# Half of a symmetric score matrix made by turning, two norms moved to VectorE, and all orders made anew

### Which function is being tuned?

```python
# layer 0: attention with 8 heads over (adj | adj.T | eye), then
x = _layernorm(x + attn_out, ln1_g, ln1_b)
ff = jax.nn.relu(x @ W1.T + b1) @ W2.T + b2
x = _layernorm(x + ff, ln2_g, ln2_b)
# layers 1 and 3 (GAT), with h = h @ W
e = leaky(e_left[:, :, None] + e_right[:, None, :])
e = jnp.where(adj == 0, NEG, e); out = softmax(e) @ h       # layer 3: then elu
# layer 2 (relational), h is the normalised hidden state
e_k = leaky(jnp.einsum('bid,bjd->bij', h * a_k[:, 0], h))   # k = 0 .. 3
scores = jnp.where(adj == k + 1, e_k, scores)               # for each k
out = jnp.einsum('bij,bjd->bid', softmax(scores), h)
```

### What does the change do?

TensorE makes three of the four 128x128 blocks of each relation's scores. The picks read the block above the diagonal twice: once with its own adjacency, and once, in the place of the block below, with the adjacency's lower block turned (`adj_turned`, copied over the lower block by VectorE in `relations_back`). TensorE turns the picked block (`rel_back`), and ScalarE applies the leaky slope in three operations, the last one out of PSUM. The norms of the two GAT layers are applied by VectorE as (x - mean) * rstd, with relu moved into ScalarE's copy of the turned rows; GpSimd makes rstd alone for them. The gain and offset of the norm ahead of the feed-forward go into W1 and b1 at the start. The penalty for layer 3 gets a ring of 3. Banks, lags (1 to 11, of which 11 is the store alone) and the orders of all engines are new.

```diff
-    ("gat1_logits", 6, 1), ("rel_scores3", 7, 2), ("tail_turned", 5, 0), ("gat3_probs", 8, 1),
-    ("hidden1", 5, 0), ("hidden0", 5, 1), ("gat3_out", 8, 2), ("gat1_probs", 6, 0), ("ffn_out", 5, 1),
-    ("rel_probs", 7, 2), ("neg_max", 3, 1), ("gat1_out", 6, 0), ("rel_out", 7, 2), ("front_turned", 1, 1),
-    ("adj_both", 1, 2), ("o_turned", 4, 0), ("rel_turned", 6, 2), ("qk", 1, 1), ("v", 1, 2),
-    ("gat3_turned", 7, 0), ("ctx_turned", 4, 0), ("gat3_values", 7, 1), ("attn_out", 4, 2),
-    ("rel_scores0", 6, 0), ("gat1_turned", 5, 2), ("gat3_logits", 7, 1), ("gat1_values", 5, 0),
-    ("rel_scores1", 6, 2), ("rel_scores2", 6, 0),
+    ("hidden0", 6, 2), ("rel_back", 8, 1), ("adj_turned", 7, 0), ("gat3_out", 9, 0), ("gat1_probs", 7, 2),
+    ("ffn_out", 6, 1), ("gat1_out", 7, 2), ("rel_probs", 8, 1), ("neg_max", 4, 0), ("rel_out", 8, 1),
+    ("front_turned", 2, 2), ("adj_both", 2, 0), ("v", 2, 2), ("rel_turned", 7, 1), ("o_turned", 5, 0),
+    ("qk", 2, 1), ("gat3_turned", 8, 0), ("ctx_turned", 5, 2), ("attn_out", 5, 2), ("gat3_values", 8, 0),
+    ("rel_scores0", 7, 1), ("gat3_logits", 8, 0), ("gat1_turned", 6, 2), ("rel_scores1", 7, 1),
+    ("rel_scores2", 7, 0), ("gat1_values", 6, 2), ("tail_turned", 5, 1), ("gat1_logits", 6, 0),
+    ("rel_scores3", 7, 2), ("gat3_probs", 8, 1), ("hidden1", 5, 0),
 )
 NAMES = [name for name, _, _ in USES]
 BANK = {name: b for name, _, b in USES}
 BANKS = 1 + max(BANK.values())
 
 
-FIRST, LAST = 0, 8
+FIRST, LAST = 1, 11
...
-R_R1, R_X1B, R_R2, R_X, R_VALS, R_Y, R_YREL, R_U, R_PR, R_PRT, R_PEN, R_HID = 2, 2, 2, 2, 2, 1, 2, 1, 1, 1, 1, 1
+R_R1, R_X1B, R_R2, R_X, R_VALS, R_Y, R_YREL, R_U, R_PR, R_PRT, R_PEN, R_HID = 2, 2, 2, 2, 2, 1, 2, 1, 1, 1, 3, 1
...
+        def twice(b):
+
+            t = b[:, 0:P]
+            return bass.AP(t.tensor, t.offset, [list(t.ap[0]), [P, 2], [P, 2], [1, P]])
...
+            def rstd(name, g):
+                if g is None:
+                    return
+                v = g.place(2)
+                pool.wait_ge(moments_done[name], g.done(2))
+                if g.has(2):
+                    pool.wait_ge(y_done[name], g.past(2, 2))
+                pool.tensor_scalar(ve_t[name][:, v], mv_t[name][:, v, :, 1], 1.0, EPS, ALU.mult, ALU.add)\
+                    .then_inc(rstd_done[name], 1)
+                pool.wait_ge(rstd_done[name], g.part(2, 1))
+                pool.tensor_tensor(rstd_t[name][:, v], ve_t[name][:, v], minus_half[:], ALU.pow)\
+                    .then_inc(rstd_done[name], 1)
...
-                act.activation(hT_t[name][:, g.place(2)], bank(f"{name}_turned")[:, 0:N], ACT.Identity)\
+                act.activation(hT_t[name][:, g.place(2)], bank(f"{name}_turned")[:, 0:N],
+                               ACT.Relu if name in ON_VECTOR else ACT.Identity)\
...
-                act.activation(x1T[:, g.place(2)], bank("tail_turned")[:, 0:N], ACT.Identity,
-                               scale=ln1g_c[:, 0:1], bias=ln1b_c[:, 0:1]).then_inc(emptied["tail_turned"], 1)
+                act.activation(x1T[:, g.place(2)], bank("tail_turned")[:, 0:N], ACT.Identity)\
+                    .then_inc(emptied["tail_turned"], 1)
...
+                act.wait_ge(filled["rel_back"], g.done())
                 if g.has(1):
                     act.wait_ge(pr_done["rel"], g.past(1, 2))
-                act.activation(e_t["rel"][:], u_t["rel"][:, g.place(R_U)], ACT.Prelu, alpha=SLOPE).then_inc(leaky_done, 1)
+                u, e = u_t["rel"][:, g.place(R_U)], e_t["rel"]
+                act.activation(e[:, 0], u[:, 0], ACT.Prelu, alpha=SLOPE)
+                act.activation(e[:, 1, P:N], u[:, 1, P:N], ACT.Prelu, alpha=SLOPE)
+                act.activation(e[:, 1, 0:P], bank("rel_back")[:, 0:P], ACT.Prelu, alpha=SLOPE).then_inc(leaky_done, 1)
...
-                dve.tensor_copy(w1T[:], s_ps[:, 1].rearrange("p a n -> p (a n)")
-                                .rearrange("p (f n) -> p f n", f=FT))
+
+                dve.tensor_scalar(w1T[:], s_ps[:, 1].rearrange("p a n -> p (a n)")
+                                  .rearrange("p (f n) -> p f n", f=FT), ln1g_c[:, 0:1], None, ALU.mult)
+                folded = e_t["gat1"][:].rearrange("p t n -> p (t n)").rearrange("p (f d) -> p f d", f=FT)
+                dve.tensor_tensor(folded, w1_in[:], ln1b_b[:].rearrange("p (o d) -> p o d", o=1)
+                                  .broadcast_to([P, FT, P]), ALU.mult).then_inc(b1_folded, 1)
+                dve.wait_ge(b1_folded, 1)
+                dve.tensor_reduce(b1_more[:], folded, AX_X, ALU.add).then_inc(b1_folded, 1)
+                dve.wait_ge(b1_folded, 2)
+                dve.tensor_tensor(b1_c[:], b1_c[:], b1_more[:], ALU.add)
...
+            def normalise(name, g):
+
+                if g is None:
+                    return
+                v = g.place(2)
+                dve.wait_ge(rstd_done[name], g.done(2))
+                if g.has(R_Y):
+                    dve.wait_ge(filled[f"{name}_turned"], g.past(R_Y))
+                for t in range(T):
+                    dve.tensor_scalar(y_t[name][:, g.place(R_Y), t], x_t[name][:, g.place(R_X), t],
+                                      mv_t[name][:, v, t, 0:1], rstd_t[name][:, v, t:t + 1],
+                                      ALU.subtract, ALU.mult).then_inc(y_done[name], 1)
+
...
+            def relations_back(g):
+
+                if g is None:
+                    return
+                dve.wait_ge(filled["adj_turned"], g.done())
+                dve.wait_ge(edges_done, g.done())
+                dve.wait_ge(pen_ready[1], g.done())
+                dve.wait_ge(pen_ready[3], g.done())
+                dve.tensor_copy(adj_b[:, g.place(R_ADJ), 1, 0:P], bank("adj_turned")[:, :].bitcast(BF16)[:, 0:P])\
+                    .then_inc(emptied["adj_turned"], 1)
+
...
-                dve.copy_predicated(u_t["rel"][:, g.place(R_U)], rel_is[:, r],
-                                    bank(use)[:, :].rearrange("p (t n) -> p t n", t=T)).then_inc(rel_picked, 1)
+                dve.copy_predicated(u_t["rel"][:, g.place(R_U)].rearrange("p t (c n) -> p t c n", c=T),
+                                    rel_is[:, r].rearrange("p t (c n) -> p t c n", c=T),
+                                    twice(bank(use))).then_inc(rel_picked, 1)
...
+            def adj_turned(g):
+
+                if g is None:
+                    return
+                bank_free("adj_turned", g)
+                pe.wait_ge(adj_kept, g.done())
+                pe.transpose(bank("adj_turned")[:, :].bitcast(BF16)[:, 0:P], adj_b[:, g.place(R_ADJ), 1, 0:P], identb[:])\
+                    .then_inc(filled["adj_turned"], 1)
+
+            def rel_back(g):
+
+                if g is None:
+                    return
+                bank_free("rel_back", g)
+                pe.wait_ge(rel_picked, g.done(RELS))
+                turn(bank("rel_back")[:, 0:P], u_t["rel"][:, g.place(R_U), 1, 0:P]).then_inc(filled["rel_back"], 1)
+
...
-                for t in range(T):
-                    ins = pe.matmul(bank(use)[:, t * N:(t + 1) * N], hTa[:, r, t * P:(t + 1) * P],
-                                    hT_t["rel"][:, g.place(2)], start=True, stop=True)
-                ins.then_inc(rel_filled, 1)
+                h = hT_t["rel"][:, g.place(2)]
+                pe.matmul(bank(use)[:, 0:N], hTa[:, r, 0:P], h, start=True, stop=True)
+                pe.matmul(bank(use)[:, N:N + P], hTa[:, r, P:N], h[:, P:N], start=True, stop=True).then_inc(rel_filled, 1)
...
+                pick(at(7), 0)
+                moments("ln1", at(5))
+                masked_max(3, at(8))
+                max_chunk(at(3), 3)
+                pick(at(7), 1)
+                pick(at(7), 2)
+                max_chunk(at(3), 4)
+                penalty(3, at(6))
+                relation(at(7), 3)
+                penalty(1, at(6))
+                pick(at(7), 3)
+                stats("front", at(1))
+                masked_max(1, at(6))
+                max_chunk(at(3), 5)
+                relations_back(at(6))
+                moments("front", at(1))
+                max_chunk(at(3), 6)
+                max_chunk(at(3), 7)
+                relation(at(6), 0)
+                elu_recip(at(8))
+                picked_max(at(7))
...
             def iteration(at):   # TensorE
+                hidden(at(6), 0)
+                scores_chunk(at(4), 6)
+                rel_back(at(8))
+                adj_turned(at(7))
+                turned_chunk(at(5), 6)
+                scores_chunk(at(4), 7)
+                layer_out("gat3", at(9))
+                probs("gat1", at(7))
+                ffn_out(at(6))
+                layer_out("gat1", at(7))
```

More of the change, by code:

```diff
@@ L825, in beginning @@
             def beginning(at):
-                normalise("front", at(1))
+                normalise("front", at(2))
+                exps(at(5), 5)
+                turned("front", at(2))
+                exps(at(5), 6)
+                exps(at(5), 7)
+                part1(at(2))
```

(213 more changed lines are left out.)

452 lines of the change are left out of this document (109 added, 343 removed).

### Where does the old version spend its time?

How to read it: one execution, slowest core, us unless ns; L and a number is a source line. 1 busy time by engine, 2 the same in 40 slices (tenths; PEclk the granted TensorE clock), 3 DMA queues, 4 the chain that set the end, 5 groups by cost and what they waited for, 6 DMA issues and landing times.

```text
span 872.6 us, 23524 instructions
## 1 busy us (share of the span) xinstructions
PE 806.2 (92%) x6360; PEld 663.2 (76%) x6360; DVE 716.4 (82%) x3093; ACT 728.8 (84%) x1793; POOL 500.4 (57%) x1129
## 2 busy tenths in 40 slices
PE   3688999999999999999999999999999999998663
PEld 2356788888888888888888888888888888776442
DVE  3676899999999999999999999999999998866541
ACT  1256799999999999999999999999999999888642
POOL 2336566666666766666666667666666665444320
PEclk9689999999999999999999999999999999999875
DMA  3542222222232222322222222232222222000000
GB/s 89 135 118 76 80 65 75 62 74 75 79 77 71 81 77 57 80 72 62 75 75 80 73 76 80 65 77 69 75 63 74 75 68 62 8 8 7 8 6 12
DMA packets 91921, 57.63 MB, mean 66 GB/s; under 512 B 10896, under 2 KB 87696, under 8 KB 91792
## 3 DMA queue, kind: packets, MB, share of 16 engines
q1 hardware_dynamic: 90016, 55.29, 23.4%
q10 hardware_dynamic: 1776, 0.85, 0.4%
HBM read 39.07 MB, written 16.78 MB: 64 GB/s over the span
## 4 chain that ended last, share of the span: by engine, by line
PE 84%; issue 5%; DVE 3%; ACT 3%; POOL 2%; DMA 2%; SPq 1%; POOLq 0%; DVEq 0%; ACTq 0%
PE small L1577 13%; PE small L1345 13%; PE small L1603 10%; PE small L1539 6%; PE o_ps L1494 6%; PE small L1527 6%; PE st_ps L1479 6%; PE s_ps L1449 6%; PE st_ps L1477 6%; PE small L1553 4%; PE small L1426 3%; PE small L1436 2%; PE small L1516 2%; DMA bqkv_c<-in_L_gnn_bqkv_dram 1%; PE small L1414 1%
## 5 line engine op out<-in xcount | busy, mean ns | idle before, releaser
L1055 DVE CUSTOM_DVE_ANT_0 masked<-s_ps,pen 128x256 bf16<-128x256 f32 x512 | 189.5, 413 | 5.5 <-PE s_ps L1449 5.4
L701 ACT ACTIVATE pT<-st_ps 128x512 f32<-128x512 f32 x256 | 153.4, 601 | 5.1 <-PE st_ps L1479 4.9
L1577 PE MATMUL small<-hT_rel,hTa 128*128 128x256 f32 x512 | 132.6, 393 | 0.0
L1160 DVE COPY_PREDICATED u_rel<-rel_is,small 128x512 f32<-128x512 uint16 x128 | 93.5, 730 | 21.0 <-PE small L1577 20.0
L1577 PEld LDWEIGHTS small<-hT_rel,hTa 128*128 128x128 f32 x512 | 91.8, 195 | 11.9 <-ACT vals_gat L754 0.3
L1479 PE MATMUL st_ps<-qs,ks 98*128 98x256 bf16 x512 | 98.5, 273 | 0.0
L1449 PE MATMUL s_ps<-ks,qs 96*128 96x256 bf16 x512 | 94.4, 276 | 4.3 <-DMA ks<-scratch_dram 2.4
L1477 PE MATMUL st_ps<-pen,identb 128*128 128x512 bf16 x256 | 97.7, 381 | 0.1
L432 POOL TENSOR_SCALAR vareps_ln<-moments_ln 128x2 f32<-128x2 f32 x64 | 12.3, 191 | 123.6 <-DVE moments_ln L1011 123.6
L1479 PEld LDWEIGHTS st_ps<-qs,ks 98*128 98x128 bf16 x512 | 50.5, 99 | 34.7 <-issue 0.6
L1603 PE MATMUL small<-vals_gat,prT_gat 128*128 128x129 f32 x512 | 70.5, 281 | 2.4 <-ACT prT_gat L809 1.6
(11 more groups left out here) (158 smaller groups left out, 2271.1 us busy)
## 6 DMA issues: line engine op xcount, KB each, us to landing
scratch_dram<-parts SPq DMA_DIRECT2D x32, 384.0 KB, 2.4
qs<-scratch_dram SPq DMA_DIRECT2D x192, 64.0 KB, 2.9
ks<-scratch_dram SPq DMA_DIRECT2D x192, 64.0 KB, 2.9
adj_i<-in_adj_dram SPq DMA_DIRECT2D x32, 256.0 KB, 2.9
x<-in_x_dram SPq DMA_DIRECT2D x32, 128.0 KB, 2.3
out_dram<-x SPq DMA_DIRECT2D x32, 128.0 KB, 1.9
hid<-in_L_gnn_W_dram ACTq DMA_DIRECT2D x2, 256.0 KB, 6.4
qs<-mT SPq DMA_DIRECT2D x32, 8.0 KB
```

The source lines that it names most:

```text
L701: act.activation(pT[:, n % R_PT], st_ps[:, s % 2], ACT.Exp, scale=QK_SCALE).then_inc(exp_done, 1)
L1055: ins = dve.tensor_tensor_reduce(masked[:, t, i], s_ps[:, t, i], pen0[:, g.place(R_PEN0), t], -1.0, -LOWEST, ALU.add, ALU.min, mx[:, g.pla ...
L1577: ins = pe.matmul(bank(use)[:, t * N:(t + 1) * N], hTa[:, r, t * P:(t + 1) * P], hT_t["rel"][:, g.place(2)], start=True, stop=True)
```

### What were the times without the change?

| | value |
|---|---|
| median time | 877.67 us |
| profiled execution, its own time | 874.36 us |
| its span | 872.6 us |
| TensorE matmul busy | 806.2 us (92%) |
| ScalarE busy | 728.8 us (84%) |
| VectorE busy | 716.4 us (82%) |
| GpSimd busy | 500.4 us (57%) |

### What happened to the run time?

Change in run time: +2.1%.

The changed kernel takes 895.01 us (median of four runs, 892.61 to 895.61) beside 876.7 us for the kernel before: a ratio of 1.0208, 95% interval 1.0178 to 1.0239. It is slower by 18.3 us. The profiled execution has a span of 890.8 us.

What follows compares the result with a forecast made beforehand. TensorE was taken to set the pace at 24.0 us per graph. Of 0.64 us net saved per graph, 0.45 us was taken as kept over 32 graphs, 14 us in all, giving 863.5 us, between 851 and 875.

Steps and rivals of the forecast that it cites:

- VectorE takes the norms at 0.26 us each, 1.2 us per graph with the copy: VectorE: four new operations at 0.26 us plus 0.2 us for copying the turned adjacency, raising it from 21.9 to 23.1 us.
- The same operations cost the same after a new order: VectorE: its existing 21.9 us of work per graph was carried over unchanged into the 23.1 us expected.
- The halved scores save 0.86 us per graph, 0.64 net: TensorE: four halved score matmuls save 0.86 us per graph; two new transposes at about 0.11 us each leave 0.64 net.
- TensorE without idle time sets the pace by itself: Middle of the run, 300 to 500 us: TensorE, busy 199.98 of 200 us, sets the pace at 24.0 us per graph.
- ScalarE is relieved: ScalarE: four GAT norms of 0.48 us go, against two more launches in the leaky step.
- Two engines at the limit wait for each other: TensorE at 23.4 us and VectorE at 23.1 us per graph wait for each other, above all around the picks.
- the ends: Where the pipeline fills and drains: TensorE has idle time, 34 of the first 60 us busy, so its saving counts little.
- The way to the slower side: VectorE's new operations are dear or precede scores TensorE needs drained: 1 us stall per graph, 885 us; chance of slower 0.11.

### Why was the prediction wrong?

The forecast was 863.5 us and faster; measured were 895.0 us and slower. In the middle of the run a graph took 24.0 us before the change and 24.7 after it.

**The main cause.** Some operations of VectorE on SBUF wait when they start while GpSimd is in one of its elementwise operations, and after the change such waits lie on the chain that sets the pace. With GpSimd's nine elementwise stages cut to a few columns and nothing else changed, the changed kernel took 864.2 us in place of 895.0 and 23.6 us per graph; the same cut in the kernel before gave 872.6 in place of 876.3, at the same 24.0 us per graph (one run of each cut kernel). So some 31 us of the changed kernel come and go with the length of GpSimd's stages, and hardly any of the old one's. The cut also shortens GpSimd's own latency; but from 300 to 700 us neither the changed kernel nor its cut form shows an operation of TensorE waiting for GpSimd, ScalarE's one wait for it stays (6.2 us and 7.1 us), and VectorE's operations do shrink: per graph 0.73 us at the norms, 0.46 at the penalties (the masks of the GAT layers), 0.19 at the comparisons (the adjacency against each relation's number), as busy time over 32 graphs.

In the timeline a comparison that starts at 430.65 us, 0.11 us into a product of GpSimd, takes 0.82 us and ends 0.15 us after it; without GpSimd beside it a comparison takes 0.28 us. In another order of the same work an operation of 285 ns took 1,286 ns through two GpSimd operations. The Trainium skill, page "SBUF — State Buffer", section "SBUF: two separate sides", states that VectorE and GpSimd share one pair of ports as an exclusive lock, that whichever starts first holds it for its whole instruction, and that this touches VectorE's operations in a two-port mode, and those with two SBUF inputs against a GpSimd operation that reads SBUF. The traces agree for GpSimd's sums, products and clearing. They differ for its power over two columns: 16 comparisons that started on the mean 0.39 us before the end of one took 268 ns, so it did not hold them up.

**"VectorE takes the norms at 0.26 us each, 1.2 us per graph with the copy": the step that failed.** They cost 0.49 us each, 1.96 us per graph, and with the copy 2.2. The prediction had VectorE at 23.1 us per graph, below TensorE's 23.4; it came to 24.0, above. The 0.26 was taken from the norm's statistics over the same columns, which show no such waits (283 ns before the change, 282 after). With GpSimd's stages short the norm takes about 0.31 us of busy time; most of the rest is waiting, and with only 8 of 128 columns its record was still 604 ns long.

**The same operations cost the same after a new order: assumed and not said, and wrong.** In the middle the comparison went from 282 to 427 ns and the penalty from 272 to 594, because the new order puts them beside GpSimd's sums and products: 1.2 us per graph together there, 0.84 over all 32 graphs. Elsewhere the new order took such waits away (over all graphs the masked maxima of the GAT layers fell from 1.89 to 1.54 us per graph and elu's end from 0.44 to 0.28, just as they did in the old order with GpSimd's stages cut), but the new ones stand between the last picks and the feed-forward's first product: TensorE's weight load there waits 13.8 us in 16 graphs for the pick. VectorE's busy time rose by 1.9 us per graph (716.4 to 776.8 us in all), to 194 of 200 in the middle.

**"The halved scores save 0.86 us per graph, 0.64 net": right as a count of work, wrong as time.** With three of the four blocks multiplied in the old order, and nothing turned or moved, the time fell by 5.9 us, not 27; multiplying all four blocks in the changed kernel added 5.5 us, not 28. The reading behind it, that TensorE without idle time sets the pace by itself, was too strong: with 0.86 us less to do it still showed 200.00 of 200 us busy, and the pace fell by 0.25 us. In the timelines a matmul's record is often 0.38 us long where the next one starts 0.22 us later, so by my estimate waits of up to some 0.15 us hide in it. The Trainium skill warns of this row in general, page "Perfetto Trace Analysis", section "Identifying the Most-Contended Engine": matmul busy time is a bad measure of how near TensorE is to its limit, since matmuls are pipelined. ScalarE was busy for 94 to 95% of that stretch; what set its pace isn't shown.

**"ScalarE is relieved": right and worth nothing here.** It fell to 87% busy, but it hadn't been what the changed order waited for. With the norms put back there at one pair of places the kernel took 910.7 us, and TensorE then waited 0.85 us per graph for ScalarE's norm. Time saved over a graph isn't room at the place where it is needed.

**"Two engines at the limit wait for each other": right in kind.** VectorE came to 97% and TensorE waits for it. The prediction allowed 0.64 - 0.45 = 0.19 us per graph for this and for the ends together; the pace came out 1.1 us above the forecast one (24.7 measured, 24.0 - 0.45 = 23.55 forecast). The way to the slower side that it named, a stall of 1 us per graph from dear norms, was the right story, with too small a chance (0.11 for slower). Its time of 885 us was summed too low: 1 us over 32 graphs on top of 863.5 makes 895.5. The 1 us wasn't worked out from anything, so that this comes near 895.0 is luck.

**What stays open.** How much of the 18 us is the order and how much the norms wasn't separated. Norms on VectorE in the old order gave 910.9 us, so they are dear there as well; the half alone in the old order took 963.2 us in my placement, which prices the placement. A moved order that keeps all work and removes the waits wasn't found. The one tried cut VectorE's busy time from 194 to 186 of 200 us and still took 898.1 us, with a new wait at elu's end on the chain; so the waits' sum alone doesn't give the time, and the order has a part that no run prices. The runs with short GpSimd stages leave work out, so their 864.2 us is no time that a whole kernel has reached. GpSimd's lists and VectorE's would have to be laid out against each other.

### What carries over to other kernels?

Before work goes from ScalarE to VectorE, look at what GpSimd does at that moment. In these traces norms, comparisons and penalties, which read and write SBUF, cost their own time plus the rest of GpSimd's sum, product or clearing in progress, and the profile books the wait as busy time of VectorE; the statistics (282 ns) and the picks out of PSUM (725 to 731 ns) kept their length. When the mean of an unchanged operation moves between two kernels, lay the two engines' timelines side by side. And don't read TensorE at 100% as slack-free work: take its work away in one cheap run, and see how much of it the time gives back.

### What did the runs show that I had not expected?

- An operation's length on VectorE can be nearly independent of its size: 638 ns mean for 128 columns and 604 for 8, both beside GpSimd's operations, against 346 for 128 columns where GpSimd's stages are short.
- VectorE can be passed over twice: with positions moved, an operation of 1,286 ns began 0.08 us into one GpSimd sum, and the clearing that followed it ran first too. In the changed kernel itself a norm took 1,220 ns in the same way.
- GpSimd's length alone doesn't tell whether VectorE waits: beside a power over two columns, 0.70 us long, comparisons kept their 0.27 us.
- TensorE's busy time was 200.00 of 200 us with 0.86 us per graph less work.
- Two kernels show a chain of waits that is TensorE without a gap, and differ in pace: 24.0 us per graph before, 23.6 after the change with short GpSimd stages. So with the waits short, 0.4 of TensorE's 0.64 us comes back.
